# FP4 weight quantisation: gate and up weights rounded by TensorE in PSUM, scaled by VectorE, down weights by GpSimd

### Which function is being tuned?

```python
def fp4_quant_dequant(x):            # blocks of 16 along the last dim
    scale = jnp.maximum(jnp.max(jnp.abs(xb), axis=-1, keepdims=True) / 6.0, 1e-12)
    xn = xb / scale
    idx = jnp.searchsorted(_MID, jnp.abs(xn))
    return _GRID[idx] * jnp.sign(xn) * scale      # 0 .5 1 1.5 2 3 4 6
def _L0_ffn_ref(x, w_gate, w_up, w_down):         # 704x256, 704x256, 256x704
    gate, y = fp4_linear(x, w_gate), fp4_linear(x, w_up)
    return fp4_linear(jax.nn.silu(gate) * y, w_down)
x = x + 0.5 * _L0_ffn_ref(_layernorm(x), ...)     # the first FFN
x = x + _L0_attn_ref(_layernorm(x), ...)          # mamba block and MLP
x = x + 0.5 * _L0_ffn_ref(_layernorm(x), ...)     # the last FFN, same weights
```

### What does the change do?

Gate and up weights are joined on the host into one array of 1,408 rows, laid out so that each partition's elements of a job are contiguous; it is taken in three jobs of 1024, 1024 and 768 columns (the first loaded in two halves). `x` is laid out in pairs of tiles on the host in the same way. For these jobs the normalised values stay in PSUM, TensorE adds and subtracts the magnitude there with two bf16 matmuls per bank (identity and minus identity), and VectorE multiplies the codes by the block scale; GpSimd takes no part. The PSUM banks are seeded first by transposes of the identity. The two down jobs (704 columns) lose all VectorE passes but the maximum and the inverse: GpSimd normalises in place, adds, subtracts and scales. The maxima and inverses move from PSUM to SBUF. `keep_going` runs of dummy transposes are cut (18 to 8 ahead of the first x, the 14 ahead of the first gate/up product and the 8 and 6 ahead of weight turns are gone). `PLAN` is reordered.

```diff
-            PIECES = 3
+            PIECES = 4
-            jobs = [(src, part, at) for src, at in ((gate_w, 0), (up_w, F)) for part in range(2)]
-            jobs += [(down_w, part, None) for part in range(D // P)]
+            jobs = [range(at, min(at + PIECES, ROWS)) for at in range(0, ROWS, PIECES)] + [None] * (D // P)
+            GU = J - D // P
...
         def normal_dve(dve, j):
+            if j >= GU:
+                return
...
-        def codes_dve(dve, j):
-            dve.wait_ge(w_abs_ready, j + 1)
-            dve.tensor_tensor(w[j][:, :], w_magic[j % 3][:, :], y_w, ALU.add).then_inc(w_codes_ready, 1)
+        def normal_pool(pool, j):
+            if j >= GU:
+                pool.wait_ge(w_chains[j % 2], j // 2 * W_STEPS + 3)
+                pool.tensor_tensor(blocks(w[j][:, :], FP4_BLOCK), blocks(w[j][:, :], FP4_BLOCK),
+                                   spread(w_inv[j % 2][:, 0:F // FP4_BLOCK], FP4_BLOCK), ALU.mult).then_inc(w_norm_ready, 1)
...
+        def round_pe(pe, j):
+            for n, cols in parts(j):
+                pe.wait_ge(w_abs_ready, 2 * j + n + 1)
+                to, magic = y_w[j][n][:, 0:cols.stop - cols.start], w_magic[j % 3][:, cols]
+                pe.matmul(to, ident_b[:, :], magic, start=False, stop=False, skip_group_check=True)
+                pe.matmul(to, minus_ident_b[:, :], magic, start=False, stop=True, skip_group_check=True)\
+                  .then_inc(w_codes_ready, 1)
+        def scale_codes_dve(dve, j):
...
+                dve.wait_ge(w_codes_ready, 2 * j + n + 1)
+                dve.tensor_tensor(blocks(wq[j % 2][:, cols], FP4_BLOCK), blocks(y_w[j][n][:, 0:cols.stop - cols.start], FP4_BLOCK),
+                                  spread(w_scale[j % 3][:, of_blocks(cols)], FP4_BLOCK), ALU.mult).then_inc(w_row_ready, 1)
...
         def codes_pool(pool, j):
+            ch = Chain(pool, w_code_ready, j - GU, 3)
+            pool.wait_ge(w_abs_ready, 2 * GU + j - GU + 1)
+            magic = w_magic[j % 3][:, 0:F]
+            ch.done(pool.tensor_tensor(w[j][:, :], magic, w[j][:, :], ALU.add))
+            ch.done(pool.tensor_tensor(w[j][:, :], magic, w[j][:, :], ALU.subtract))
...
+            ch.step(pool.tensor_tensor(blocks(wq[j % 2][:, 0:F], FP4_BLOCK), blocks(w[j][:, :], FP4_BLOCK),
+                                       spread(w_scale[j % 3][:, 0:F // FP4_BLOCK], FP4_BLOCK), ALU.mult))
...
-        PLAN = [("amax", 0), ("inverse", 0), ("normal", 0), ("magnitude", 0), ("first_ffn", -4), ("first_ffn", -3),
-                ("amax", 1), ("inverse", 1), ("codes", 0), ("normal", 1), ("magnitude", 1), ("amax", 2), ("inverse", 2),
-                ("turn_weights", 0), ("codes", 1),
-                ("first_ffn", -2, {6: [("normal", 2)]}), ("magnitude", 2), ("rest_weights", 0), ("turn_first_x",), ("turn_weights", 1), ("amax", 3),
-                ("inverse", 3), ("codes", 2), ("normal", 3), ("magnitude", 3), ("rest_weights", 1), ("rest_first_x",),
-                ("first_gate_up", 0), ("amax", 4), ("inverse", 4), ("codes", 3),
-                ("first_ffn", -1, {6: [("normal", 4)]}), ("turn_weights", 2), ("magnitude", 4), ("rest_weights", 2),
-                ("amax", 5), ("inverse", 5), ("turn_weights", 3), ("first_gate_up", BANK), ("low_weights", 3), ("codes", 4),
-                ("normal", 5), ("first_ffn", 0, {2: [("magnitude", 5)], 6: [("round", 5)]}), ("turn_weights", 4),
-                ("first_ffn", 1, {1: [("rest_weights", 4), ("scale_codes", 5)], 4: [("turn_weights", 5)]}),
+        PLAN = [("amax", 0), ("inverse", 0), ("normal", 0), ("magnitude", 0), ("round", 0),
+                ("first_ffn", -4), ("first_ffn", -3),
+                ("amax", 1), ("scale_codes", 0), ("turn_weights", 0),
+                ("first_ffn", -2, {3: [("rest_weights", 0)], 6: [("inverse", 1), ("normal", 1)]}),
+                ("magnitude", 1), ("turn_first_x",), ("rest_first_x",), ("round", 1), ("first_gate_up", 0),
+                ("amax", 2), ("inverse", 2), ("scale_codes", 1), ("normal", 2), ("turn_weights", 1), ("magnitude", 2), ("round", 2),
+                ("amax", 3), ("inverse", 3), ("normal", 3),
+                ("first_ffn", -1, {3: [("rest_weights", 1)], 6: [("scale_codes", 2)]}), ("first_gate_up", BANK),
+                ("amax", 4), ("inverse", 4), ("normal", 4), ("turn_weights", 2), ("magnitude", 3), ("rest_weights", 2),
+                ("codes", 3), ("first_ffn", 0, {3: [("magnitude", 4)]}), ("codes", 4),
+                ("first_ffn", 1, {1: [("turn_weights", 3)], 2: [("rest_weights", 3)], 4: [("turn_weights", 4)]}),
```

More of the change, by code:

```diff
@@ L173, in build @@
         with ExitStack() as early:
-            PIECES = 3
-            WIDTH = 2 * PIECES * P
+            PIECES = 4
+            WIDTH = PIECES * D
             NB = WIDTH // FP4_BLOCK
-            SPLIT = WIDTH // D * P
-            jobs = [(src, part, at) for src, at in ((gate_w, 0), (up_w, F)) for part in range(2)]
-            jobs += [(down_w, part, None) for part in range(D // P)]
+            ROWS = 2 * F // P
+            DOWN_TILES = KF // 2
+            jobs = [range(at, min(at + PIECES, ROWS)) for at in range(0, ROWS, PIECES)] + [None] * (D // P)
             J = len(jobs)
-            w = [sb(f"w{j}", [P, WIDTH], ctx=early) for j in range(J)]
+            GU = J - D // P
+            widths = [F if job is None else len(job) * D for job in jobs]
+            w = [sb(f"w{j}", [P, widths[j]], ctx=early) for j in range(J)]
             wq = [sb(f"wq{j}", [P, WIDTH], ctx=early) for j in range(2)]
@@ L184, in build @@
             w_scale = [sb(f"w_scale{j}", [P, NB], ctx=early) for j in range(3)]
+            w_amax, w_inv = ([sb(f"{n}{j}", [P, NB], ctx=early) for j in range(2)] for n in ("w_amax", "w_inv"))
         with ExitStack() as middle:
@@ L226, in build @@
         banks = [g[:, n * BANK:(n + 1) * BANK] for g in gu for n in range(3)] + [xd[:, :], hT_ps[:, :]]
[L227 to L231, removed]
+        turned = [banks[n] for n in (1, 2, 1, 2, 5, 7, 5, 7, 2, 7)]
+        held = [0, 0, 1, 2, 0, 0, 5, 6, 0, 8]
+        y_w = [(banks[3], banks[4]) if j % 2 == 0 else (banks[5], banks[7]) for j in range(GU)]
         ip, tr, sc, yx, seg, yi = banks[0:3], banks[2], banks[3], banks[4], banks[5:7], banks[7]
@@ L249, in build @@
         down_banks = down_ps, banks[3][:, 0:D]
-        id_ready, zeros, const_in = (sem(n) for n in ("id_ready", "zeros", "const_in"))
+        id_ready, banks_ready, const_in = (sem(n) for n in ("id_ready", "banks_ready", "const_in"))
         x_in = [sem(f"x_in{q}") for q in range(TILES // 2)]
-        w_in = [sem(f"w_in{j}") for j in range(J)]
+        w_in = [sem(f"w_in{j}") for j in range(J + 1)]
         w_chains = [sem(f"w_chain{j}") for j in range(2)]
@@ L350, in magnitude, with square, raised @@
             return act.activation(magic, y, ACT.Abs, scale=MAGIC)
-        curves = iter(range(J + CURVED_X))
+        squares = [0]
+        def square(act, y, magic):
+            act.activation(magic, y, ACT.Square, scale=CURVE).then_inc(squared, 1)
+            squares[0] += 1
+            return squares[0]
+        def raised(act, magic, count):
+            act.wait_ge(squared, count)
+            return act.activation(magic, magic, ACT.Identity, bias=least_step[:, 0:1])
         def curve(act, y, magic):
-            act.activation(magic, y, ACT.Square, scale=CURVE).then_inc(squared, 1)
-            act.wait_ge(squared, next(curves) + 1)
-            return act.activation(magic, magic, ACT.Identity, bias=least_step[:, 0:1])
+            return raised(act, magic, square(act, y, magic))
         def x_steps(i):
@@ L368, in turns_of @@
         def turns_of(j):
-            _, part, at = jobs[j]
             for t in range(2):
-                if at is None:
-                    tiles = slice(t * PIECES, (t + 1) * PIECES)
-                    yield ([(t * PIECES + n) * P for n in range(PIECES)],
+                if jobs[j] is None:
+                    tiles, part = slice(t * DOWN_TILES, (t + 1) * DOWN_TILES), j - GU
+                    yield ([(t * DOWN_TILES + n) * P for n in range(DOWN_TILES)],
                            [dn[:, tiles, part * P:(part + 1) * P] for dn in (dn_hi, dn_lo)])
                 else:
-                    cols = slice(at + part * SPLIT, at + (SPLIT if part == 0 else F))
-                    yield ([n * D + t * P for n in range(PIECES)], [g[:, t, cols] for g in (gu_hi, gu_lo)])
+                    cols = slice(jobs[j].start * P, jobs[j].stop * P)
+                    yield ([n * D + t * P for n in range(len(jobs[j]))], [g[:, t, cols] for g in (gu_hi, gu_lo)])
         turns = [(j, cols, halves) for j in range(J) for cols, halves in turns_of(j)]
-        EARLY = 2 * (J - D // P)
+        EARLY = 2 * GU
         def bank_of(u):
@@ L398, in load_quantized, with parts, of_blocks @@
+        def parts(j):
+            return [(n, slice(n * BANK, min((n + 1) * BANK, widths[j]))) for n in range(2)]
+        def of_blocks(cols):
```

(111 more changed lines are left out.)

55 lines of the change are left out of this document (25 added, 30 removed).

### What did one profiled run look like?

One profiled execution on the slowest core, in us unless ns is written; L12 is line 12 of the kernel. 1 busy time (PEld: TensorE's weight loads), 2 busy tenths in 40 slices (PEclk: granted clock), 3 DMA queues, 4 the chain that ended last, 5 costly groups with the idle time before them and its releaser, 6 DMA issues.

```text
span 239.3 us, 3811 instructions; the slowest of 8 cores (238.0 to 239.3 us)
## 1 busy us (share of the span) xinstructions
PE 207.1 (87%) x1253; PEld 168.2 (70%) x1253; DVE 183.8 (77%) x408; ACT 158.0 (66%) x344; POOL 143.5 (60%) x210
## 2 busy tenths in 40 slices
PE   0059699989999998899998899999898998988975
PEld 0048477678888887777675446857698997777975
DVE  3899968978988777685988856687957377799881
ACT  2368668667787778779767778573374566645642
POOL 3288875965976864694797666854615022535660
PEclk9999979999999999999999999999999999999999
DMA  6999600000000000000000000000000000000001
GB/s 158 271 311 305 146 15 1 1 0 3 0 0 0 4 0 0 3 1 0 0 3 0 22 0 1 3 1 0 4 0 3 0 0 0 3 1 0 0 25 66
DMA packets 8051, 8.08 MB, mean 34 GB/s; under 512 B 2592, under 2 KB 7200, under 8 KB 8032
## 3 DMA queue, kind: packets, MB, share of 16 engines
q1 hardware_dynamic: 8032, 7.84, 11.5%
HBM read 7.19 MB, written 0.52 MB: 32 GB/s over the span
## 4 chain that ended last, share of the span: by engine, by line
PE 56%; ACT 14%; DVE 12%; POOL 8%; issue 5%; DMA 3%; SPq 1%; DVEq 0%; POOLq 0%
PE gu L315 5%; PE gu L316 5%; PE hT_ps L325 4%; PE gu L320 4%; PE hT_ps L1588 3%; PE xd L320 3%; PE xd L315 3%; PE xd L316 3%; DMA w<-in_L_ffn_w_gate 3%; PE hT_ps L332 2%; POOL hq L593 2%; PE gu L1213 2%; PE gu L1578 2%; POOL hq L596 2%; PE gu L1217 2%
## 5 line engine op out<-in xcount | busy, mean ns | idle before, releaser
L315 PE MATMUL gu<-gu_hi,f_xT_hi 128*128 128x512 f32 (+1 forms) x70 | 28.1, 401 | 0.2
L316 PE MATMUL gu<-gu_lo,f_xT_hi 128*128 128x512 f32 (+1 forms) x70 | 26.7, 381 | 0.0
L593 POOL TENSOR_TENSOR hq<-h_magic,h_room 128x704 f32<-128x704 bf16 (+1 forms) x12 | 18.1, 1507 | 13.8 <-DVE h_room L695 13.8
L579 POOL TENSOR_TENSOR xq<-x_magic,f_xn 128x256 f32<-128x256 bf16 x12 | 8.6, 719 | 21.2 <-DVE f_xn L685 21.1
L320 PE MATMUL gu<-gu_hi,f_xT_lo 128*128 128x512 f32 (+1 forms) x72 | 21.3, 377 | 0.0
L325 PE MATMUL gu<-ident,wq 128*128 128x128 f32 x24 | 4.8, 334 | 15.0 <-POOL wq L461 14.4
L596 POOL TENSOR_TENSOR hq<-hq,scale 128x704 f32<-128x704 f32 (+1 forms) x12 | 16.1, 1345 | 0.9
L315 PE MATMUL xd<-dn_hi,hT_hi 128*128 128x256 f32 x60 | 16.3, 295 | 0.0
L316 PE MATMUL xd<-dn_lo,hT_hi 128*128 128x256 f32 x60 | 15.4, 280 | 0.0
L315 PEld LDWEIGHTS gu<-gu_hi,f_xT_hi 128*128 128x128 f32 x70 | 13.5, 192 | 2.2 <-DVE w L446 0.4
L316 PEld LDWEIGHTS gu<-gu_lo,f_xT_hi 128*128 128x128 f32 x70 | 13.5, 193 | 1.5
(11 more groups left out here) (365 smaller groups left out, 758.4 us busy)
## 6 DMA issues: line engine op xcount, KB each, us to landing
in_raw<-in_L_attn_in_proj_w SPq DMA_DIRECT2D x1, 1160.0 KB, 10.8
X<-in_L_attn_x SPq DMA_DIRECT2D x4, 256.0 KB, 8.0
fc_raw<-in_L_attn_fc_w SPq DMA_DIRECT2D x1, 1024.0 KB, 14.7
pj_raw<-in_L_attn_proj_w SPq DMA_DIRECT2D x1, 1024.0 KB, 16.6
w<-in_L_ffn_w_down SPq DMA_DIRECT2D x2, 352.0 KB, 8.0
out_raw<-in_L_attn_out_proj_w SPq DMA_DIRECT2D x1, 512.0 KB, 11.6
out_x<-X SPq DMA_DIRECT2D x4, 128.0 KB, 1.7
w<-in_L_ffn_w_gate SPq DMA_DIRECT2D x1, 384.0 KB, 3.4
```

The source lines that it names most:

```text
L315: pe.matmul(out, w_hi, m_hi, start=start, stop=False, skip_group_check=shared)
L316: return pe.matmul(out, w_hi, m_lo, start=False, stop=False, skip_group_check=shared)
L579: pool.tensor_tensor(xq[:, par], x_magic[:, par], f_xn[:, par], ALU.subtract).then_inc(xcode_ready, 1)
L593: pool.tensor_tensor(hq[:, odd, cols], h_magic[:, odd, cols], h[:, odd, cols], ALU.subtract)\
```

### How fast was the old version?

| | before |
|---|---|
| three runs, median (lowest to highest) | 242.58 us (242.49 to 242.91) |
| profiled execution, span of the slowest core | 239.3 us (all cores: 238.0 to 239.3) |
| busy: PE / DVE / ACT / POOL | 207.1 / 183.8 / 158.0 / 143.5 us |
| DMA packets | 8051 for 8.08 MB, 2592 of them under 512 B |
| chain that ended last, by engine | PE 56%, ACT 14%, DVE 12%, POOL 8%, issue 5%, DMA 3% |

### What did the forecast say?

The first 50 us of weight quantisation were taken to bound the gain, TensorE the rest; GpSimd's queue ending near 46 us, 2 to 3 us before 48.6, gave 242.6 - 2.4 = 240.2 us, range 237.0 to 242.8 us.

### Did it help?

New time over old: 1.0191, so slower.

| | before | after |
|---|---|---|
| median of five runs (lowest to highest) | 242.58 us (242.49 to 242.91) | 248.16 us (245.90 to 264.27) |
| ratio to before | | 1.0191, 95% interval 1.0149 to 1.0232 |
| profiled execution: span of the slowest core | 239.3 us | 244.6 us (its time 246.3 us) |
| busy PE / DVE / ACT / POOL | 207.1 / 183.8 / 158.0 / 143.5 us | 212.5 / 178.8 / 156.5 / 137.5 us |

The kernel became about 4.6 us slower (1.91% of 242.58). One of its five runs, 264.27 us, was a disturbed one and is left out of the ratio; the other four have a median of 247.23 us. VectorE, ScalarE and GpSimd all have less to do than before, and yet the end comes later.

The account below looks back on a forecast made before the run.

Parts of the forecast that it names:

- only the time up to the first transpose of a hidden tile counts: First 50 us, weight quantisation: afterwards TensorE limits with unchanged work, so only moving that transpose earlier from 48.62 us counts.
- The forecast 5 us less of VectorE: Weight quantisation: VectorE's 17.2 us become about 10.5 plus 1.7 us, about 3 us of it before the second tile's quantisation.
- GpSimd's eight passes over the down weights: Weight quantisation: four GpSimd passes over each of two 704-column jobs, about 11.5 us, where GpSimd had 19 us.
- The magnitude of the first down job at about 30 us: ScalarE's magnitude for the first down job, at about 30 us, starts the GpSimd queue ending near 46 us.
- the sum that gave the time: GpSimd's queue from the magnitude at about 30 us to near 46 us, 2 to 3 us before 48.6; 2.4 us taken.
- The first gate/up product should come some 5 us earlier: Gate/up jobs: 4.1 us latency each becomes two short matmuls per bank and one VectorE pass of about 1.3 us.
- 15.7 us of GpSimd's work: GpSimd's queue behind the magnitude: codes 4.5 us, x tile 1.9, codes 4.5, x tile 1.9, hidden tile 2.9 us.
- two x tiles on the way: GpSimd's queue: one x tile behind each down job's codes, ahead of the first hidden tile, 1.9 us each.
- The slower case of the prediction: GpSimd's serial down jobs slip 4 us behind ScalarE's late magnitude, first hidden tile waits: about 243.8 us; slower 0.14.
- The removed dummy transposes: TensorE in the first 50 us: dummy transposes called part of its work; no cost given for cutting them.

### Why was the prediction wrong?

The main cause of the loss is the place of one job in ScalarE's order. The magnitude of the first down job (two activations that prepare the rounding of its weights) stood behind the high copies of the last turned gate/up job and ahead of its low copies, although its input had been ready since 25.7 us. ScalarE idled 3.57 us before those copies and finished the magnitude only at 36.1 us. Two things waited for that: GpSimd's down jobs, which need the magnitude, and the first tile's last gate/up product, which needs the low copies made behind it. With that one job moved ahead of the copies the kernel took 243.7 us, and the ratio to the kernel before fell from 1.0191 (1.0149 to 1.0232) to 1.0077 (1.0044 to 1.0110): 2.8 of the 4.6 us.

A second, smaller cause is in all likelihood TensorE at its lower clock. With dummy transposes (transposes of no use, which only keep TensorE busy) put into its idle stretches alone the ratio was 1.0134 (1.0114 to 1.0153), 1.4 us less than the change, with intervals that just touch. With both edits it was 1.0043 (1.0022 to 1.0063); beside the first edit the dummies' 0.34% lies within the intervals. So the size of this cause is not settled. The last 0.43%, 1.0 us, no run explains. The trace with both edits shows ScalarE making the second down magnitude (1.6 us) right ahead of the first tile's SiLU, at 35.6 to 37.2 us, and from the last third of that tile's product to its SiLU 4.2 to 4.6 us where the kernel before needs 3.1. That would cover the rest, but moving this magnitude was not tried.

Point by point:

- That only the time up to the first transpose of a hidden tile counts was right. That transpose moved by 5.2 us, from 48.62 to 53.78 us, and the span by 5.3 us.
- The forecast 5 us less of VectorE came (busy 183.8 to 178.8 us), and GpSimd's eight passes over the down weights took 11.7 us, where 11.5 were forecast. Neither decided the outcome. The Trainium skill, page "Perfetto Trace Analysis", section "Identifying the Most-Contended Engine", says to optimise the engine of highest occupancy first, and to judge TensorE by other measures. VectorE was the fullest of the engines beside TensorE between 16 and 24 us (7.62 of 8 us); it was relieved to 6.22, and the kernel became slower, so in this stretch that relief did not pay. The Trainium skill, page "Perfetto Trace Analysis", section "Optimization Strategy", says to find the gaps of an engine and what blocks it there. This case agrees: the 3.57 us gap of ScalarE and the 4.07 us gap of GpSimd, both in the slowest core, led to the cause.
- "The magnitude of the first down job at about 30 us" is the step that failed in the sum that gave the time: it was ready at 36.1 us, and the first hidden transpose, forecast near 46 us, came at 53.78 us. The prediction gives no working for it. It holds if ScalarE runs the job soon after its input is there; with the job moved ahead of the copies the magnitude was ready at 30.9 us in the same core.
- "The first gate/up product should come some 5 us earlier" failed with it. Its first third did come earlier (20.5 us against 23.9) and so did its second (29.7 against 31.4), but its last third came later (36.9 against 34.5), and the SiLU behind it moved from 37.55 to 42.14 us. The prediction summed the work that was taken out of each job and did not follow the order of ScalarE, whose copies and magnitudes of different jobs hold each other up.
- From the magnitude to the first hidden transpose the prediction had 15.7 us of GpSimd's work, and the trace has 17.6. Most of the difference lies in the two x tiles on the way, forecast at 1.9 us each and measured at 2.3 and 3.0.
- The slower case of the prediction was GpSimd's four-pass down jobs behind a late magnitude, 243.8 us. It named the event and the chain that ended last rightly: in all eight cores the first hidden transpose comes 17.64 or 17.65 us behind GpSimd's first down addition. It had the magnitude 4 us late, and it was 6. And it missed that a second wait is nearly as late: the transpose also comes at least 11.05 us behind the first tile's SiLU, which was held up by the same magnitude, and GpSimd's chain exceeds that by only 0.6 us in six cores and 1.1 and 1.6 us in two. So when the two rounding passes of each down job, 6.1 us in all, were left out, the ratio stayed at 1.0192 (1.0147 to 1.0236). The length of GpSimd's jobs can be worth 0.6 to 1.6 us here, and not the 4.6.
- The removed dummy transposes were named as part of TensorE's work and then given no price. Cut from the kernel before alone they cost 0.29% (0.18 to 0.40), and the first hidden transpose came 2.5 us later on average over the cores. In the changed kernel the lower clock lasted longer: in its slowest core matmuls of 512 columns start every 0.43 us between 27 and 40 us, in that of the kernel before at that pace only near 32 us, and every 0.24 us at 38 us. The Trainium skill, page "TensorE: Matmul & The Clock Gate", section "What's actually happening", states that the half rate is the default and that activity releases it. The traces agree with the two rates, 0.43 us against 0.24 us for the same instruction, and with the order: after TensorE's wait of 1.69 us for the low copies the lower pace lasts on, through work without a gap, up to 40.0 us, and in the kernel without that wait the same product runs at the upper one.

### What carries over to other kernels?

Work taken off a busy engine is worth nothing if the path runs through another engine's order: before summing savings, write down the order of the engine that serves all jobs (here ScalarE) and ask for each of its steps which input it waits for and which ready work stands behind it. A gapless engine in the chain of waits is not proven to be worth its length: leave part of its work out, see whether the time moves, and look for a second wait that ends just before it. Dummy work that keeps TensorE at its upper clock belongs in the sum of a change that removes it or lengthens the waits around it.

### What did the runs show of the hardware?

- The clock column can show 1.00 where TensorE runs at half speed. In the kernel before with fewer dummies six cores show 1.00 throughout from 8 to 48 us, and in the slowest of them matmuls of 512 columns started 0.43 us apart at 34 us. That the column stands at 1.00 until a first change is recorded would explain it, and was not tested.
- With a burst of 16 transposes at 1.6 us, and 9 us without work behind it, the column shows 0.5 to 0.6 between 8 and 16 us in six of eight cores, and the time stays where it was (ratio 0.9999, 0.9986 to 1.0011).
- In some executions single cores are 1.5 us longer in a stretch near 100 us, where their clock is 0.79 for 8 us (two cores in the run with the early burst: 192.2 and 192.3 us from the first hidden transpose to the end, against 190.6 to 190.8 in the others). As the slowest core counts, such a core is worth up to 0.6%. The profiled executions of the kernels before and after had none. This may be one reason for their spans differing by 5.3 us where the times differ by 4.6.
